# Zero products on TensorE in three waits, GpSimd's third split behind the path, leaf counts copied first

**Trace summary.** One profiled execution on the slowest core, in us unless ns is written; L12 is line 12 of the kernel. 1 busy time (PEld: TensorE's weight loads), 2 busy tenths in 40 slices (PEclk: granted clock), 3 DMA queues, 4 the chain that ended last, 5 costly groups with the idle time before them and its releaser, 6 DMA issues.

```text
span 399.4 us, 9203 instructions
## 1 busy us (share of the span) xinstructions
PE 360.2 (90%) x2573; PEld 262.7 (66%) x2577; DVE 250.7 (63%) x678; ACT 149.6 (37%) x470; POOL 120.6 (30%) x241
## 2 busy tenths in 40 slices
PE   0699999999799999987678799999999998899976
PEld 0467778999587888856534366666656664566655
DVE  1646877992524345184887677679986665568732
ACT  1335546400302305004604266554556655444600
POOL 7200002400000000062740155446555554455510
PEclk9999996555599999996889899999999999999989
DMA  7931124710599900000051359999999999996001
GB/s 205 266 90 41 39 74 123 198 40 2 164 377 387 377 12 0 2 0 2 0 202 62 107 164 386 381 387 387 386 370 387 387 386 386 386 384 244 2 1 64
DMA packets 51783, 78.45 MB, mean 196 GB/s; under 512 B 3260, under 2 KB 19223, under 8 KB 51736
## 3 DMA queue, kind: packets, MB, share of 16 engines
q1 hardware_dynamic: 50506, 76.81, 55.3%
q10 hardware_dynamic: 1230, 1.05, 1.0%
HBM read 77.21 MB, written 0.64 MB: 195 GB/s over the span
## 4 chain that ended last, share of the span: by engine, by line
PE 80%; DVE 11%; DMA 3%; issue 2%; ACT 1%; SPq 1%; DVEq 0%; POOL 0%; POOLq 0%; ACTq 0%
PE ps L1277 78%; DMA reg<-in_L_gnn_Wc_dram 3%; PE ps L1280 2%; DVE reg L1109 1%; DVE reg L906 1%; DVE reg L1061 1%; DVE stats L1051 1%; DVE reg L1271 1%; DVE cols L1137 0%; DVE stats L1076 0%; DVE reg L1102 0%; DVE reg L1131 0%; DVE reg L1103 0%; DVE acc L1073 0%; DVE rv L1055 0%
## 5 line engine op out<-in xcount | busy, mean ns | idle before, releaser
L1277 PE MATMUL ps<-reg 128*64 128x256 f32 (+5 forms) x1448 | 260.4, 336 | 5.9 <-DVE reg L1267 2.8
L1277 PEld LDWEIGHTS ps<-reg 128*64 128x64 f32 (+5 forms) x1449 | 181.8, 170 | 24.8 <-issue 8.6
L1277 PE MATMUL ps<-reg,reg_w 128*64 (+1 forms) x688 | 158.5, 388 | 5.3 <-issue 2.7
L1277 PEld LDWEIGHTS ps<-reg,reg_w 128*64 128x64 f32 (+1 forms) x688 | 94.0, 140 | 59.7 <-issue 15.2
L582 POOL TENSOR_TENSOR reg_w<-reg_w 128x128 f32 x150 | 73.4, 489 | 89.0 <-ACT reg_w L802 81.1
L1217 DVE SCALAR_TENSOR_TENSOR reg_w<-reg_w,nid,reg 128x128 f32 x167 | 65.9, 398 | 34.0 <-PE ps L1277 31.1
L801 ACT COPY reg_w<-ps 64x128 f32<-64x128 f32 x150 | 39.3, 262 | 69.1 <-PE ps L1277 69.1
L1217 DVE SCALAR_TENSOR_TENSOR reg<-reg_w,reg 128x128 f32 x150 | 50.4, 336 | 0.7 <-issue 0.7
L802 ACT COPY reg_w<-ps 64x128 f32<-64x128 f32 x150 | 39.0, 260 | 3.6
L906 DVE TENSOR_TENSOR reg<-iota,idxH 125x660 bf16<-125x660 f16 (+5 forms) x42 | 38.8, 993 | 0.0
L1280 PE MATMUL ps<-ident,reg 128*128 128x128 f32 (+4 forms) x78 | 14.5, 302 | 18.8 <-DMA reg<-in_L_gnn_We_dram 12.4
(11 more groups left out here) (254 smaller groups left out, 288.4 us busy)
## 6 DMA issues: line engine op xcount, KB each, us to landing
reg<-in_L_ffn_w2s_dram SPq DMA_DIRECT2D x127, 512.0 KB, 11.4
reg<-in_edge_attr_dram SPq DMA_DIRECT2D x13, 336.0 KB
reg<-in_L_gnn_Wc_dram SPq DMA_DIRECT2D x3, 512.0 KB, 9.0
reg<-in_L_gnn_Wn_dram SPq DMA_DIRECT2D x3, 256.0 KB, 5.6
xin<-in_x_dram ACTq DMA_DIRECT2D x1, 512.0 KB
out_dram<-reg SPq DMA_DIRECT2D x4, 128.0 KB
reg<-in_edge_attr_dram SPq DMA_DIRECT2D x13, 39.0 KB
reg<-in_L_mix_w_qkv_dram ACTq DMA_DIRECT2D x1, 384.0 KB, 7.6
```

The source lines that it names most:

```text
L1277: return e.matmul(to, lhsT, rhs, start=start, stop=stop, skip_group_check=True)
```

**Old kernel.**

| what | value |
|---|---|
| time before, median of 3 | 399.95 us (399.09 to 402.47) |
| profiled execution | 401.15 us, span 399.4 us |
| TensorE busy | 360.2 us (90%) |
| VectorE busy | 250.7 us (63%) |
| ScalarE busy | 149.6 us (37%) |
| GpSimd busy | 120.6 us (30%) |
| mean granted TensorE clock | 0.915 |
| share of TensorE in the chain that ended last | 80% |

**Reference program.**

```python
xn = layernorm(x)                                  # 625 tokens x 256
x = x + gnn(xn, edges)                             # three graph layers
      + linear_attention(xn)
def tree(x):                                       # x normalised again; 8 levels, 255 nodes
    current = zeros(T, int)
    for level in range(8):
        score = (x * w1s[current]).sum(-1) + b1s[current]
        out += (x @ w2s[current] + b2s[current]) * gelu(abs(score))
        current = 2 * current + (score > 0) + 1
x = x + tree(layernorm(x))
```

**Patch.** Products of zeros by zeros, added into banks of PSUM (`start=False`), are put on TensorE at four places: twelve behind the bias rows of the logits, eight behind the root's products and two more ahead of the leaf counts, and eight ahead of the token sort. The marker `p_root` moves behind the eight. The wait ahead of the leaf counts is on a new semaphore `s_abs`, set by the second `Abs`, where it was on `s_gw`, set by the `Gelu`. GpSimd waits for the path ahead of the third part's subtraction and no longer behind it. VectorE copies the leaf count ahead of the product `rb`, not behind it.

```diff
             e.wait_ge(x_rest, q + 1)   # GpSimd: ahead of it the second part's subtraction
...
+            e.wait_ge(path_ready, 1)
             for q, parts in enumerate((slice(0, NT - 1), slice(NT - 1, NT))):
                 e.wait_ge(x_cut, q + 3)
                 e.wait_ge(x_rest, q + 1)
                 e.tensor_tensor(xp[:, 2, parts, :], rest[:, parts, :], xp[:, 1, parts, :], ALU.subtract).then_inc(x_rest, 1)
-            e.wait_ge(path_ready, 1)
             e.wait_ge(s_gw, 1)
             e.tensor_tensor(onpath[:, :, 0:NODES], gw[:, :, 0:NODES], path[:, :, 1:NODES + 1], ALU.mult).then_inc(g_gw, 1)
...
-            c(e.activation(gw[:, 4, 0:NODES], ps[:, 7, 0:NODES], ACT.Abs))
-            c.wait()
+            e.activation(gw[:, 4, 0:NODES], ps[:, 7, 0:NODES], ACT.Abs).then_inc(s_abs, 1)
+            c.wait()
+            e.wait_ge(s_abs, 1)
             e.activation(gw[:, :, 0:NODES], gw[:, :, 0:NODES], ACT.Gelu).then_inc(s_gw, 1)
...
             e.wait_ge(path_ready, 1)
-            c(e.tensor_tensor(rb, leafb, iota[:, 0:LEAVES].unsqueeze(1).broadcast_to([128, NT, LEAVES]), ALU.mult))
             e.wait_ge(p_cnt, 1)
             e.tensor_copy(count[:, :], ps[:, 7, 0:1]).then_inc(v_cnt, 1)
+            c(e.tensor_tensor(rb, leafb, iota[:, 0:LEAVES].unsqueeze(1).broadcast_to([128, NT, LEAVES]), ALU.mult))
             c.wait()
...
+            def keep_busy(bank, n):
+                for _ in range(n):
+                    mm(ps[:, bank, :], zeros_b[:, 0:128], zeros_b[:, :], False, False)
...
+            keep_busy(7, 12)
+
             def x_T(i):
...
             for i in range(NT):
                 for k in range(2):
-                    ins = mm(ps[:, i, D:2 * D], hT[:, k, i * TP:(i + 1) * TP], w_root[:, k, :], k == 0, k == 1)
-            ins.then_inc(p_root, 1)
+                    mm(ps[:, i, D:2 * D], hT[:, k, i * TP:(i + 1) * TP], w_root[:, k, :], k == 0, k == 1)
+            keep_busy(4, 8)
+            mm(ps[:, 4, 0:D], zeros_b[:, 0:128], zeros_b[:, 0:D], False, False).then_inc(p_root, 1)
...
             e.wait_ge(made, MADE["zeros_b"])
-            e.wait_ge(s_gw, 1)
+            e.wait_ge(s_abs, 1)
+            keep_busy(7, 2)
             e.wait_ge(path_ready, 1)
...
+            e.wait_ge(s_root, NT)
+            keep_busy(3, 8)
             e.wait_ge(x_rest, 4)
-            e.wait_ge(s_root, NT)
             for i in range(NT):
                 sort_tokens(0, i)
             e.wait_ge(colp_ready, 1)
```

More of the change, by code:

```diff
@@ L327, in graph_layer @@
         x_cut, x_rest = sem("x_cut"), sem("x_rest")
-        p_lg, v_side, s_gw, path_ready, g_gw, p_root, s_root, g_acc = (sem(n) for n in (
-            "p_lg", "v_side", "s_gw", "path_ready", "g_gw", "p_root", "s_root", "g_acc"))
+        p_lg, v_side, s_abs, s_gw, path_ready, g_gw, p_root, s_root, g_acc = (sem(n) for n in (
+            "p_lg", "v_side", "s_abs", "s_gw", "path_ready", "g_gw", "p_root", "s_root", "g_acc"))
         p_cnt, v_cnt, p_pre, v_pre, p_rk, v_rank, v_Pm, p_gwT, s_gwT = (sem(n) for n in (
```

**Outcome.** Run time went down by 1.3%.

The changed kernel takes 395.31 us (median of 20 runs, 393.14 to 398.07), the kernel before 401.05 us (median of 20, 398.59 to 402.71). The ratio is 0.9867, 95% interval [0.9841, 0.9893]: 5.3 us less (401.05 x 0.0133). The 20 runs of the changed kernel fall into two groups, 12 from 393.14 to 395.41 us and 8 from 397.36 to 398.07 us, and the profiled execution, at 397.72 us, is one of the slower group.

The account below looks back on a forecast made before the run. TensorE's steps were taken to bound the kernel from the tree on, and TensorE alternating with VectorE ahead of it. Ranks 3.4 us earlier less 0.6 make 2.8 us off 399.95: 397.1 us, 80% range 395.0 to 399.8.

Parts of the forecast that it names:

- both mechanisms: Zero products holding TensorE's clock in its waits, and VectorE's path products running ahead of GpSimd's third split.
- VectorE's path products: Start of the path: with GpSimd's third split behind the path, the first two products were counted to save 1.8 us.
- the first wait: TensorE ahead of the first transposes: twelve zero products hold the clock, 5.3 us at 0.54 shrink; counted 2.2 us.
- The leaf counts: Behind the path: TensorE, busy with zeros, starts only 2.6 us earlier; full clock adds 0.8 us, ranks 3.4 us earlier.
- The token sort: Behind the counts: the 5.91 us sort gets quicker, but off the path, as the next products wait for VectorE's columns.
- the price put on the idle time behind the sort: TensorE idles about 2 us; the 6.72 us of work behind may fall to the lower clock: 0.5 to 0.8 us lost.
- the end moves with the tree's start: From 222.83 us the chain is TensorE's own steps, loads follow them, so the end moves with whatever starts the tree.
- The strongest way to the other side: Zeros fail to hold the clock, overrun tiles and path; the sort's idle drops it again: 400.5 us, no own chance.

**Why the prediction was right, and where its terms were off.**

Forecast: 2.8 us faster, 397.1 us. Measured: 395.31 us, ratio 0.9867, 5.3 us faster. The direction and both mechanisms were right, the size about half. The kernel before takes 401.05 us over 20 runs, not the 399.95 us of the three that were known, which hides part of the miss: the time was missed by 1.8 us, the gain by 2.5 us. The time lies 0.3 us inside the lower end of the stated range (395.0 to 399.8 us), and a gain of over 1% had been given a chance of 0.27 only, against 0.69 for a change within 1%.

The main cause is two costs of about 2 us each taken off the chain between graph layers and tree. First, VectorE's path products (the one-hot paths through the tree) took 4.59 us beside GpSimd's third split (its subtraction for the third bf16 part of the tokens) and take 2.64 us with the split behind them, 1.95 us less (forecast: 1.8 us); with this move undone alone the ratio was 0.9955, with the move alone 0.9943. Second, the clock in the first wait, TensorE's for the normalised tiles: from the first normalised tile to the first comparison of logits the trace had 7.80 us and has 6.08 us; without the twelve zero products alone it was 8.00 us, and the ratio 0.9959. Together these two are 3.67 us, where the section between graph layers and tree shrank by 3.91 us. The forecast for that section was 2.8 us; the rest of the 5.3 us is outside it, was not forecast, and is not explained in full.

The first wait, forecast at 2.2 us, gave 1.72 us in the trace of the changed kernel, because the clock fell even so, at about 181.7 us, and ran at 0.50 until 185 us. The trace of the kernel without the zeros at the sort shows the same fall (6.09 us). Where the clock held (the traces of three other kernels with these zeros) the stretch was 5.77 to 5.78 us, a gain of 2.0 us. In one point the trace differs from the Trainium skill: "TensorE: Matmul & The Clock Gate", section "What's actually happening", says that the clock is set by how busy TensorE has been. Here it fell although TensorE was busy for 3.34 of the 3.50 us before, with products of one row until 180.3 us and then with zeros. It rose again behind 2.6 us of zero products and the first transposes. Why it fell in two of five such traces was not tried.

The leaf counts, TensorE's next work behind the path, were forecast to win less than the path, because TensorE comes late behind ten or eleven zero products. They do start 1.32 us behind the path (196.82 against 195.50 us), where the kernel before started them 0.14 us behind it; but full clock gives this back, and from the path's end to the first product with the counts it is 3.89 us, 0.23 us less than before. The forecast had a loss of 0.6 us there (3.4 us earlier ranks out of 2.2 and 1.8), so this term was off by 0.8 us. Without these ten products the trace shows much the same from logits to counts, 9.77 us for 9.82 us, because VectorE's product for the leaf numbers then meets GpSimd's split and takes 2.30 us where it took 1.12 us.

The token sort was rightly said to be off the path, because the next products wait for VectorE's columns (its table of each token's leaf and weights): it took 4.24 us after 5.91 us, and the stretch from the first product with the counts to the columns stayed 8.37 us. Left without its eight zero products the kernel took 394.52 us, no more than with them. The step that failed is the price put on the idle time behind the sort, 0.5 to 0.8 us for a fallen clock: TensorE waited 1.82 us there and the clock stayed at 1.00, so that columns to tree took 13.36 us after 13.37 us.

The other failed step is that the end moves with the tree's start, neither more nor less. From the tree's first step to the end the trace had 176.57 us and has 174.88 us, 1.69 us less: 0.95 us in the tree's steps and 0.74 us behind the last of them. Behind the last step the eight traces show two lengths: 16.5 us at a clock of 1.00 in three of them, that of the changed kernel among them, and 17.3 us in the other five, where the last products ran partly at the lower clock (before: 0.57 from 384 to 388 us). Four of these five kernels have a part of the change, so this is no plain gain of it. The tree's steps took 157.0 us in the two traces whose clock stayed at 1.00 over the first 20 us (the split's move alone; the change without the zeros at the counts) and 158.1 to 159.3 us in the six where it fell (a mean of 0.91 over these 20 us), those of before (159.32 us) and after (158.37 us) among them. Some 1.4 us go with the clock there, and the change did not win them. What of the 1.69 us the change brings and what is the luck of one trace stays open.

The strongest way to the other side that the prediction named, zeros that run at the lower clock past the arrival of tiles and path, was half there: most of them ran at the lower clock, and they ended at 184.27 us, 0.78 us behind the start of the first tile, where the transposes had begun 0.47 us behind it before; by the stretch as a whole (6.08 us where it is 5.78 us at full clock) that cost 0.3 us.

**What to carry to other kernels.**

Before a small operation on the path is called slow, look at what another engine does beside it: seven products of at most 640 elements a row cost 4.59 us instead of 2.64 us, and the cure was to move one wait by a few lines. Then look at where the moved work lands, because the clash moves with it: the same move alone held up the permutation matrices by 1.2 us (2.76 us for 1.57 us) and gave back 2.1 of 3.4 us. Filling a wait with idle products paid here only where the work behind it is on the path: twelve of them brought about 2 us in the stretch behind them, eight ahead of a sort with slack brought nothing, ten ahead of the counts won in clock what they cost in delay.

**What the runs showed of the hardware.**

One VectorE product with ten elements a row took 1.71 us while GpSimd's subtraction of 2.13 us ran, ending at 194.09 us where the subtraction ended at 194.04 us, and 0.18 us in two kernels with the subtraction behind it. A product of 640 elements took 1.12, 2.30 and 2.69 us where GpSimd was at work when it started. Where the product started 0.04 to 0.05 us ahead of GpSimd, as in the kernel before, it took 0.82 us, and GpSimd's operation took 3.08 us where it took 2.44 us in the changed kernel. The Trainium skill, "SBUF — State Buffer", section "SBUF: two separate sides", says that the two engines share one pair of ports, that the operation that starts first holds it to its end, and that a VectorE operation with two inputs in SBUF needs it against a GpSimd operation that reads SBUF; these numbers agree.

A wait does not tell by its length alone whether the clock falls. Ahead of the tree's first step TensorE waited 2.51 us in the kernel before and 2.52 us in that with the split's move alone; from 225 to 226 us, soon behind that step, the clock was 0.50 in the one and 1.00 in the other. Ahead of the columns TensorE kept 1.00 across 1.82 us of idle, but in the kernel without zeros at the sort it came back at 0.55 from 2.03 us of idle, and with the split's move alone at 0.55 and 0.50 from 3.22 us.
